# Masked attention in a two-layer language model: the turning of the sums ahead of the first pass, projections dealt to other places, the normalisation a group sooner

## Chip, cores and metric

The kernel runs on one core of one Trainium2 chip (trn2), as one launch. The metric is device time in microseconds (us) of that core; the runs of the kernel before took 3960.61 us in the median of three (3959.95 to 3973.84).

## The reference

A small language model of two layers on 16 sequences of 512 tokens, width 256, all in float32: an embedding with a spectral part, a differential attention, a mixture of 32 experts (top 1) with a shared expert, a masked ("sparse") attention, and a mixture of 16 experts (top 2). The change touches the masked attention alone:

```python
qkv = (hidden_states @ qkv_w.T + qkv_b).reshape(bsz, tgt_len, 3, H, D)      # H = 16 heads of D = 16
...
attn = jnp.einsum('bhqd,bhkd->bhqk', q, k) / jnp.sqrt(jnp.float32(D))
k_keep = max(1, int(tgt_len * SPARSITY))                                     # 204 of 512 keys
rs_t = jnp.transpose(routing_scores, (0, 2, 1))
_, top_idx = jax.lax.top_k(rs_t, k_keep)
keep = keep.at[jnp.arange(bsz)[:, None, None], jnp.arange(H)[None, :, None], top_idx].set(True)
sparse = jnp.where(keep[:, :, None, :], attn, NEG_INF)
w = jax.nn.softmax(sparse.astype(jnp.float32), axis=-1).astype(q.dtype)
out = jnp.einsum('bhqk,bhkd->bhqd', w, v)
```

The hidden state passes a layer normalisation first, and `out` is added to it.

## The kernel before

`masked_attention` (L1230) works on 64 groups G of four heads: batch b = G // 4, g = G % 4. Each engine has its own program, a Python loop over G that is written out in full, and waits on semaphores; nothing is reordered at run time. The stage issues no DMA after its first loads.

What a group needs, by the helpers of the TensorE program (L1311 to L1499):
- `gather` (L1354): one-hot products pick the 204 kept keys and values of four heads into the bank `gat`; ScalarE copies it to `kT` and `kvraw` (`put_k`, L1673).
- `turn_q` (L1342): transposes of q, as "qT1" for pass 1 and, with the negated maximum beside it, as "qT2" for pass 2; ScalarE copies each out (`copy_q`, L1669). `turn_v` (L1370): two transposes of the values; VectorE copies (`put_v`, L1537).
- `pass1` (L1378): scores with the queries on the partitions, two halves; VectorE takes the maximum of each (`maximum`, L1530).
- `pass2` (L1390): scores with the keys on the partitions, two halves of 102 keys; ScalarE takes the exponential of each (`exps`, L1680).
- `values` (L1399): products with v and a column of ones into the bank `sums`, two halves; ScalarE copies them to `sumT` (`copy_sums`, L1684); `turn_sums` (L1411) transposes them back, four transposes; VectorE divides and adds to the hidden state (`finish`, L1543).

For a coming batch, `project` (L1321) makes "X0", "X1" (transposes of the normalised x; ScalarE copies them, `copy_x`, L1665), "KV0" to "KV3" (keys and values of 128 tokens each) and "Q0", "Q1" (VectorE adds the bias and copies, L1503). The tables MIDDLE and LATE (L1238) say which of them stand in which group: MIDDLE behind `values(G, 0)`, LATE behind `pass1(G + 2, 1)`. `coming` (L1243) gives their batch.

The score tile takes four of the eight PSUM banks, so pass 1 and pass 2 of all groups share one tile, half by half. `sums` and `gat` take one each, and two `work` banks serve all turnings and projections in turn. The list `order` (L1248) numbers all uses of the work banks; use n takes bank n % 2, and TensorE's `claim` (L1314) waits before it until use n - 2 has been emptied by ScalarE (X, qT1, qT2) or by VectorE (the others):

```python
                if n >= 2:
                    wait_emptied(pe, *order[n - 2])
```

TensorE's loop is L1457 to L1499, ScalarE's L1700 to L1713: exps(G, 0), copy_sums(G - 1), copy_q("qT2", G + 1), put_k(G + 3), copy_q("qT1", G + 3), exps(G, 1), copies of x. VectorE's is L1619 to L1661: selection for G + 4 (L1524), a round of the search for the kept keys of batches 8 to 15 (26 rounds, groups 0 to 25), put_v, the first maximum of G + 2, two more selections (L1526), in some groups the statistics of the layer normalisation (L773, L777), finish(G - 1), the rest of the round, MIDDLE projections, the second maximum, the normalisation's apply (L788), LATE projections. POOL computes the power of the variance between the two (L779). Groups 26 and 27 (TURN_AT, RANK_AT) also turn and rank the kept keys of the second half of the batches.

Of the kernel before, what the change touches and what calls it, by code (L numbers as in the profile page):

```python
# [17 lines left out]
B, T, D = 16, 512, 256  # L18
V, D_EMB = 64, 179
# [178 lines left out]
NG = 4  # L198
# [1028 lines left out]
GROUPS = B * NG  # L1227


def masked_attention(nc, A, S, H):  # L1230
# [4 lines left out]
    PRO = (("X0", 0), ("X1", 0), ("KV0", 0), ("KV1", 0), ("KV2", 0), ("KV3", 0), ("Q0", 0), ("Q1", 0),  # L1235
           ("X0", 1), ("X1", 1), ("KV0", 1), ("KV1", 1), ("KV2", 1), ("KV3", 1), ("Q0", 1),
           ("qT1", 0), ("V", 0), ("qT1", 1), ("V", 1), ("qT1", 2), ("qT2", 0))
    MIDDLE = {0: ("Q1",), 1: ("X0", "X1"), 2: ("KV1",), 3: ("KV3",)}  # L1238
    LATE = {0: (), 1: ("KV0",), 2: ("KV2",), 3: ("Q0",)}
    TURN_AT = ROUNDS  # L1240
    RANK_AT = ROUNDS + 1

    def coming(G, table):  # L1243

        b = G // NG + (2 if G % NG else 1)
        return [(key, b) for key in table[G % NG]] if b < B else []

    order = list(PRO)  # L1248
    for G in range(GROUPS):
        order += [("qT2", G + 1)] * (G + 1 < GROUPS) + [("V", G + 2)] * (G + 2 < GROUPS) + [("qT1", G + 3)] * (G + 3 < GROUPS)  # L1250
        order += [("S", G - 1)] * (G > 0) + coming(G, MIDDLE) + coming(G, LATE)
        order += [("turn", 1)] * (G == TURN_AT) + [("rank", 1)] * (G == RANK_AT)
    order.append(("S", GROUPS - 1))
    number = {e: n for n, e in enumerate(order)}
# [2 lines left out]
    with ExitStack() as ctx:  # L1257
# [11 lines left out]
        qT1, qT2 = m.sb("qT1", [P, 2, T]), m.sb("qT2", [P, 2, T])  # L1269
# [41 lines left out]
        def _(pe):  # L1311
# [58 lines left out]
            def turn_v(G):  # L1370
                pe.wait_ge(kvraw_ready, G + 1)
                claim("V", G)
                for kc in range(2):
                    mm = nc.tensor.transpose(bank("V", G)[0:HALF_KEEP, kc * P:(kc + 1) * P],
                                             kvraw[:, G % 2, kc * HALF_KEEP:(kc + 1) * HALF_KEEP], ident[:, :])
                mm.then_inc(work_full, 1)
# [80 lines left out]
            for G in range(GROUPS):  # L1457
                n = min(G + 2, GROUPS)
                pe.wait_ge(max_ready, 2 * n)
                pass2(G, 0)  # L1460
                if G:
                    values(G - 1, 1)
                if G + 1 < GROUPS:
                    turn_q("qT2", G + 1)
                if G + 2 < GROUPS:
                    turn_v(G + 2)
                pe.wait_ge(exp_done, 2 * G + 1)
                if G + 2 < GROUPS:
                    pass1(G + 2, 0)
                if G + 3 < GROUPS:  # L1470
                    gather(G + 3)
                    turn_q("qT1", G + 3)
                if G + 2 < GROUPS:
                    pe.wait_ge(max_ready, 2 * G + 5)
                pass2(G, 1)
                values(G, 0)
                if G:
                    turn_sums(G - 1)
                for key, b in coming(G, MIDDLE):
                    project(key, b)  # L1480
                pe.wait_ge(exp_done, 2 * G + 2)
                if G + 2 < GROUPS:
                    pass1(G + 2, 1)
                for key, b in coming(G, LATE):
                    project(key, b)
                if G == TURN_AT:
                    pe.wait_ge(kept_ready, 2)
                    claim("turn", 1)
                    for c in range(TPB):
                        mm = turn_kept(1, c, bank("turn", 1)[:, c * P:(c + 1) * P])  # L1490
                    mm.then_inc(work_full, 1)
                if G == RANK_AT:
                    pe.wait_ge(keptT_ready, 2)
                    claim("rank", 1)
                    for c in range(TPB):
                        mm = rank(1, c, bank("rank", 1)[:, c * P:(c + 1) * P])
                    mm.then_inc(work_full, 1)
# [4 lines left out]
        def _(dve):  # L1502
# [114 lines left out]
            select(3, 3)  # L1617

            for G in range(GROUPS):  # L1619
                ahead = G // NG + 2  # L1620
                if G + 4 < GROUPS:
                    if G + 4 == GROUPS // 2:
                        dve.wait_ge(posp_ready, 2)
                    select(G + 4, 1)
                if G < ROUNDS:
                    find_round(1, G)
                if G + 2 < GROUPS:
                    put_v(G + 2)
                    maximum(G + 2, 0)
                if G + 4 < GROUPS:  # L1630
                    select(G + 4, 0)
                    select(G + 4, 3)
                if G % NG == 0 and ahead < B:
                    norm.stats(nc, dve, H, ahead)
                if G:
                    finish(G - 1)
                if G < ROUNDS:
                    take_round(1, G)
                if G == TURN_AT:
                    mark_kept(1)  # L1640
                for key, b in coming(G, MIDDLE):
                    project(key, b)
                if G + 2 < GROUPS:
                    maximum(G + 2, 1)
                if G % NG == 0 and ahead < B:
                    norm.apply(nc, dve, H, ahead, lambda t: xn[:, t, :], xn_ready)
                for key, b in coming(G, LATE):
                    project(key, b)
                if G == TURN_AT:
                    dve.wait_ge(work_full, number["turn", 1] + 1)  # L1650
                    nc.vector.tensor_copy(keptT[:, :, P:2 * P], bank("turn", 1)[:, :].rearrange("p (c r) -> p c r", c=TPB)
                                          ).then_inc(keptT_ready, 1)
                    dve.wait_ge(keptT_ready, 2)
                    dve.sem_inc(dve_emptied, 1)
                if G == RANK_AT:
                    dve.wait_ge(work_full, number["rank", 1] + 1)
                    nc.vector.scalar_tensor_tensor(posp[:, :, P:2 * P], bank("rank", 1)[:, :].rearrange("p (c r) -> p c r", c=TPB), 1.0,
                                                   keptT[:, :, P:2 * P], ALU.add, ALU.mult).then_inc(posp_ready, 1)
                    dve.wait_ge(posp_ready, 2)
                    dve.sem_inc(dve_emptied, 1)  # L1660
            finish(GROUPS - 1)  # L1661

        @block.scalar
        def _(act):
            def copy_x(key, b):  # L1665
                act.wait_ge(work_full, number[key, b] + 1)
                nc.scalar.activation(xT[:, int(key[1]), :], bank(key, b)[:, :], ACT.Copy).then_inc(act_emptied, 1)

            def copy_q(key, G):  # L1669
                act.wait_ge(work_full, number[key, G] + 1)  # L1670
                nc.scalar.activation((qT1 if key == "qT1" else qT2)[:, G % 2, :], bank(key, G)[:, :], ACT.Copy).then_inc(act_emptied, 1)

            def put_k(G):  # L1673

                act.wait_ge(gat_full, G + 1)
                nc.scalar.activation(kT[:, G % 4, :], gat[:, 0:KEEP], ACT.Identity, bias=keep_row[:, 1:2], scale=keep_row[:, 0:1]
                                     ).then_inc(kT_ready, 1)
                nc.scalar.activation(kvraw[:, G % 2, :], gat[:, 0:KEEP], ACT.Copy).then_inc(kvraw_ready, 1)

            def exps(G, kc):  # L1680
                act.wait_ge(s2_full, 2 * G + kc + 1)
                nc.scalar.activation(prob[0:HALF_KEEP, kc, :, :], score[0:HALF_KEEP, :, :], ACT.Exp, scale=HD ** -0.5).then_inc(exp_done, 1)  # L1682

            def copy_sums(G):  # L1684
                act.wait_ge(av_done, G + 1)
                nc.scalar.activation(sumT[:, G % 2, :], sums[:, :], ACT.Copy).then_inc(sum_copied, 1)

            act.wait_ge(loaded, LOADED)
            for b in range(2):
                for key in ("X0", "X1"):  # L1690
                    copy_x(key, b)
            put_k(0)
            copy_q("qT1", 0)
            put_k(1)
            copy_q("qT1", 1)
            put_k(2)
            copy_q("qT1", 2)
            copy_q("qT2", 0)

            for G in range(GROUPS):  # L1700
                exps(G, 0)
                if G:
                    copy_sums(G - 1)
                if G + 1 < GROUPS:
                    copy_q("qT2", G + 1)
                if G + 3 < GROUPS:
                    put_k(G + 3)
                    copy_q("qT1", G + 3)
                exps(G, 1)
                for key, b in coming(G, MIDDLE):  # L1710
                    if key[0] == "X":
                        copy_x(key, b)
            copy_sums(GROUPS - 1)  # L1713
# [440 lines left out]
```

## Time and profile before

| | |
|---|---|
| median of three runs | 3960.61 us (3959.95 to 3973.84) |
| the profiled execution | 3964.82 us, its span 3962.4 us |
| mean granted TensorE clock | 0.897 |
| PE busy (matmul) | 3257.1 us, 82% of the span |
| DVE busy | 1974.5 us, 50% |
| ACT busy | 1371.7 us, 35% |
| POOL busy | 1123.5 us, 28% |
| exponential of the masked attention (L1682, ACT) | 128 times, 1879 ns each |
| maximum of the masked attention (L1534, DVE) | 128 times, 1859 ns each |

PE is TensorE, DVE VectorE, ACT ScalarE. The span is what the trace covers; the execution's own time is 2.4 us longer. The shares are means over all stages of the model, and the masked attention, from 2434 to 3418 us, is one of them; what bounds it has to be read within it. Granted clock 1.00 is 2.4 GHz, 0.50 is 1.2 GHz. The ends of matmuls are modelled, so a busy PE is not PE at its peak.

### The profile page before, as it was taken

To read this page: it belongs to the slowest core of one execution; us is meant where nothing else is said; L and a number is where in the kernel's file an instruction comes from. 1 tells how busy PE (TensorE), PEld (TensorE's weight loads), DVE (VectorE), ACT (ScalarE), POOL (GpSimd) and SP (SyncE) were. 2 spreads that over 40 slices of the span, in tenths; PEclk is the share of its full clock that TensorE was granted. 3 is DMA by queue.
4 is the path that set the end of the run, shared out by engine and by line. 5 is a ranking of instruction groups with operands and counts; after the bars stand their busy time and mean duration, and the time that the engine had idled before them with its cause. 6 is when DMAs were issued, how large, how long until landed. Compare 5 with 4: busy or idle time off the path is not lost. (4 is left out here: it accounts for less than half of the span.)

```text
span 3962.4 us, 63383 instructions
## 1 busy us (share of the span) xinstructions
PE 3257.1 (82%) x22020; PEld 1906.2 (48%) x22021; DVE 1974.5 (50%) x4017; ACT 1371.7 (35%) x2079; POOL 1123.5 (28%) x1159
## 2 busy tenths in 40 slices
PE   7849999999889994067999965799999998856765
PEld 6524454454356662044666632444444444455654
DVE  2136777777444446011111146678777776462433
ACT  2225555555422221011222243244444444322322
POOL 0067777777211111500000053000000000106774
PEclk9979999999889997588999988799999998557998
DMA  0000000000030000345413121000000000305655
GB/s 19 24 0 1 1 1 1 1 1 1 1 144 0 0 0 12 127 171 177 155 45 109 45 70 53 1 1 1 1 1 1 1 1 1 166 7 196 185 174 165
DMA packets 114537, 204.42 MB, mean 52 GB/s; under 512 B 20903, under 2 KB 89094, under 8 KB 106105
## 3 DMA queue, kind: packets, MB, share of 16 engines
q1 hardware_dynamic: 62521, 114.00, 8.3%
q0 software_dynamic: 23040, 56.40, 4.6%
q10 hardware_dynamic: 28800, 31.47, 2.4%
q8 instruction: 136, 2.23, 0.2%
q14 instruction: 40, 0.33, 0.0%
HBM read 119.69 MB, written 92.84 MB: 54 GB/s over the span
## 5 line engine op out<-in xcount | busy, mean ns | idle before, releaser
L482 ACT ACTIVATE dif_prob<-dif_score 128x2048 f32<-128x2048 f32 (+1 forms) x192 | 306.2, 1595 | 309.7 <-PE dif_score L554 309.7
L442 POOL TENSOR_TENSOR dif_rr<-dif_ss,dif_rms_half_neg 128x16 f32<-128x16 f32 x128 | 386.3, 3018 | 10.0
L1682 ACT ACTIVATE ma_prob<-ma_score 102x2048 f32<-102x2048 f32 x128 | 240.5, 1879 | 359.6 <-PE ma_score L1395 359.6
L722 DVE TENSOR_TENSOR ro_hs<-ro_gs,ro_pU 128x512 f32<-128x512 f32 x96 | 66.0, 688 | 555.2 <-ACT ro_gs L692 555.2
L363 DVE RECIPROCAL dif_rden<-dif_den 128x512 f32<-128x512 f32 x64 | 214.7, 3355 | 204.2 <-PE dif_den L568 204.1
L1534 DVE TENSOR_REDUCE ma_qtok<-ma_score 128x8 f32<-128x1632 f32 x128 | 238.0, 1859 | 90.5 <-PE ma_score L1386 90.4
L450 POOL TENSOR_SCALAR_AFFINE_SELECT dif_prob<-dif_prob 128x512 f32<-128x512 f32 x256 | 182.7, 727 | 241.7 <-ACT dif_prob L482 241.7
L781 POOL TENSOR_TENSOR ma_var<-ma_mv,ma_eps 128x4 f32<-128x4 f32 x16 | 3.2, 199 | 808.7 <-DVE ma_mv L777 808.7
L648 PE MATMUL ro_pG<-ro_wgu,ro_xT 128*128 x384 | 186.6, 609 | 55.5 <-DMA ro_wgu<-in_ro_gu_dram 55.5
L568 PE MATMUL dif_o<-dif_prob,dif_v 128*32 128x512 f32 (+3 forms) x2048 | 195.8, 454 | 26.5 <-DVE dif_yh L365 21.7
L554 PE MATMUL dif_score<-dif_turned 16*128 16x512 f32 (+3 forms) x2048 | 195.4, 474 | 10.4 <-ACT dif_prob L482 8.0
L1395 PE MATMUL ma_score<-ma_qT,ma_kT 17*102 17x512 f32 x1024 | 153.0, 668 | 52.4 <-DVE ma_qtok L1534 42.6
L662 PE MATMUL ro_pD<-ro_wd,ro_hT 128*128 x768 | 183.5, 382 | 12.0 <-DMA ro_wd<-in_ro_down_dram 10.7
L568 PE MATMUL dif_den<-dif_prob,dif_ones 128*32 128x512 f32 (+3 forms) x2048 | 192.0, 445 | 0.0
L648 PE MATMUL ro_pU<-ro_wgu,ro_xT 128*128 x384 | 183.0, 599 | 0.0
L662 PEld LDWEIGHTS ro_pD<-ro_wd,ro_hT 128*128 128x128 f32 x768 | 146.8, 191 | 73.7 <-issue 58.4
L687 ACT ACTIVATE ro_xT<-ro_pT 128x256 f32<-128x256 f32 x96 | 36.8, 383 | 359.8 <-DVE ro_o L1036 216.4
L1980 POOL DMA_INDIRECT scratch_slots_x<-t_xs,t_write_slot x128 | 126.5, 988 | 111.5 <-POOLq L40 69.4
L1406 PE MATMUL ma_sums<-ma_prob,ma_v 102*32 102x512 f32 x1024 | 156.8, 688 | 0.0
L554 PEld LDWEIGHTS dif_score<-dif_turned 16*128 16x128 f32 x2048 | 87.3, 186 | 130.8 <-issue 82.8
L692 ACT ACTIVATE ro_gs<-ro_pG 128x512 f32<-128x512 f32 x96 | 57.3, 597 | 267.9 <-PE ro_pU L648 267.9
L1990 POOL DMA_INDIRECT se_g<-scratch_slots_y,t_read_slot x128 | 122.7, 958 | 95.4 <-DMA scratch_slots_y<-se_o 32.9
(303 smaller groups left out, 6559.7 us busy)
## 6 DMA issues: line engine op xcount, KB each, us to landing
ro_wgu<-in_ro_gu_dram SPq DMA_DIRECT2D x32, 1024.0 KB
ro_wd<-in_ro_down_dram POOLq DMA_DIRECT2D x32, 512.0 KB
scratch_slots_x<-rl_zeros SPq DMA_DIRECT2D x16, 1024.0 KB, 15.7
se_xt<-scratch_slots_x SPq DMA_DIRECT2D x128, 128.0 KB, 2.3
scratch_slots_y<-se_o SPq DMA_DIRECT2D x128, 128.0 KB
scratch_sorted_x<-sh_zeros SPq DMA_DIRECT2D x12, 1024.0 KB
ro_xt<-scratch_sorted_x ACTq DMA_DIRECT2D x96, 128.0 KB, 2.1
scratch_sorted_y<-ro_o ACTq DMA_DIRECT2D x96, 128.0 KB
```

Source lines behind the costliest of these rows:

```text
L363: nc.vector.reciprocal(rden[:, :], den[:, :]).then_inc(rden_ready, 1)
L442: nc.gpsimd.tensor_tensor(rr[:, c], ss[:, c], half_neg[:, :], ALU.pow).then_inc(rms_ready, 1)
L450: nc.gpsimd.affine_select(x, x, [[0, GH], [1, P]], ALU.is_ge, 0.0, base=0, channel_multiplier=-1).then_inc(masked, 1)
L482: nc.scalar.activation(prob[:, s, :, 0:WIDTH[s]], score[:, :, 0:WIDTH[s]], ACT.Exp, scale=HD ** 0.5).then_inc(exp_done, 1)
L554: mm = nc.tensor.matmul(score[:, i, off:off + n], turned[r, at.half, 2 * g + 1, kc * P:(kc + 1) * P], turned[r, at.half, 2 * g, kc * P:T], ...
L568: mm = nc.tensor.matmul(out[32 * i:32 * i + 32, kc * P:T], lhs, prob[:, s, i, off:off + n], start=kc == 0, stop=kc == 2)
L648: mm = nc.tensor.matmul(bank[k][:, 0:I], xT[:, k, c, :], w(c), start=c == 0, stop=c == 1)
L662: mm = nc.tensor.matmul(pD[k][:, 0:D], hT[:, k, c, :], w(c), start=c == 0, stop=c == NI - 1)
L1395: mm = nc.tensor.matmul(score[0:HALF_KEEP, i, :], kT[r, G % 4, kc * HALF_KEEP:(kc + 1) * HALF_KEEP], qT2[r, G % 2, :], start=True, stop=True)
L1406: mm = nc.tensor.matmul(sums[32 * i:32 * i + 32, :], v1[0:HALF_KEEP, G % 4, kc, i, :], prob[0:HALF_KEEP, kc, i, :], start=kc == 0, stop=kc ...
L1534: nc.vector.tensor_reduce(out, score[:, :, :].rearrange("p h (q k) -> p h q k", q=2)[:, :, :, 0:KEEP], AX.X, ALU.max, negate=True).then_in ...
L1682: nc.scalar.activation(prob[0:HALF_KEEP, kc, :, :], score[0:HALF_KEEP, :, :], ACT.Exp, scale=HD ** -0.5).then_inc(exp_done, 1)
```

## The change

Four edits, all in `masked_attention`. TensorE's `turn_sums(G - 1)` stands in front of the wait for the first exponential and of `pass1(G + 2, 0)`, and no longer behind `values(G, 0)`. MIDDLE and LATE deal the projections to other places: one of KV0, KV2, Q0, Q1 in each MIDDLE, and in LATE X0 and X1 (g = 0), KV1 (g = 1), KV3 (g = 2) and nothing (g = 3). Statistics and apply of the layer normalisation move from g = 0 to g = 3 of the group before (batch 2 stays in group 0). The list `order` follows, and ScalarE's copies of x go by LATE.

```diff
@@ -1235,20 +1235,21 @@
-    MIDDLE = {0: ("Q1",), 1: ("X0", "X1"), 2: ("KV1",), 3: ("KV3",)}
-    LATE = {0: (), 1: ("KV0",), 2: ("KV2",), 3: ("Q0",)}
+    MIDDLE = {0: ("Q1",), 1: ("KV0",), 2: ("KV2",), 3: ("Q0",)}
+    LATE = {0: ("X0", "X1"), 1: ("KV1",), 2: ("KV3",), 3: ()}
...
-        b = G // NG + (2 if G % NG else 1)
-        return [(key, b) for key in table[G % NG]] if b < B else []
+        b = G // NG + 2
+        events = [(key, b - (key == "Q1")) for key in table[G % NG]]
+        return [(key, c) for key, c in events if c < B]
...
-        order += [("qT2", G + 1)] * (G + 1 < GROUPS) + [("V", G + 2)] * (G + 2 < GROUPS) + [("qT1", G + 3)] * (G + 3 < GROUPS)
-        order += [("S", G - 1)] * (G > 0) + coming(G, MIDDLE) + coming(G, LATE)
+        order += [("qT2", G + 1)] * (G + 1 < GROUPS) + [("V", G + 2)] * (G + 2 < GROUPS) + [("S", G - 1)] * (G > 0)
+        order += [("qT1", G + 3)] * (G + 3 < GROUPS) + coming(G, MIDDLE) + coming(G, LATE)
@@ -1464,6 +1465,8 @@
                 if G + 2 < GROUPS:
                     turn_v(G + 2)
+                if G:
+                    turn_sums(G - 1)
                 pe.wait_ge(exp_done, 2 * G + 1)
                 if G + 2 < GROUPS:
                     pass1(G + 2, 0)
@@ -1474,8 +1477,6 @@
                 pass2(G, 1)
                 values(G, 0)
-                if G:
-                    turn_sums(G - 1)
                 for key, b in coming(G, MIDDLE):
                     project(key, b)
@@ -1617,7 +1618,8 @@
-                ahead = G // NG + 2
+                ahead = 2 if G == 0 else G // NG + 3
+                norm_now = (G == 0 or G % NG == 3) and ahead < B
@@ -1630,7 +1632,7 @@
-                if G % NG == 0 and ahead < B:
+                if norm_now:
                     norm.stats(nc, dve, H, ahead)
                 if G:
                     finish(G - 1)
@@ -1642,7 +1644,7 @@
-                if G % NG == 0 and ahead < B:
+                if norm_now:
                     norm.apply(nc, dve, H, ahead, lambda t: xn[:, t, :], xn_ready)
@@ -1707,7 +1709,7 @@
-                for key, b in coming(G, MIDDLE):
+                for key, b in coming(G, LATE):
                     if key[0] == "X":
                         copy_x(key, b)
```

## Rows read from the trace of the kernel before

**Rows 1.** Windows of groups 4-27, 28-56, 57-63: length, busy PE, PEld, DVE, ACT, POOL, PEclk

```profile
2594.94:2927.74 332.80, 311.01 (x2908) 154.52 (x2907) 262.67 (x401) 151.69 (x181) 7.23 (x12) 0.96 0.01 1
2927.74:3324.50 396.76, 368.90 (x3482) 182.35 (x3481) 285.30 (x396) 182.80 (x218) 8.44 (x14) 0.97 0.01 1
3324.50:3418.00 93.50, 79.67 (x578) 33.08 (x575) 34.33 (x42) 38.15 (x39) 0.00 (x0) 0.66 0.00 1
```

**Rows 2.** Windows of groups 21 and 22, each from its first exponential

```profile
2829.55:2843.99 14.44, 13.86 (x126) 6.64 (x127) 10.61 (x15) 7.36 (x9) 0.00 (x0) 0.88 0.01 1
2843.99:2857.37 13.38, 12.99 (x122) 5.86 (x121) 10.57 (x15) 5.97 (x8) 0.00 (x0) 1.00 0.00 1
```

**Rows 3.** Timeline of PE, group 30: start us, us, instruction, idle before

```profile
2955.73 1.12 PE L1395 MATMUL ma_score<-ma_qT,ma_kT 17*102 17x512 f32 x8
...
2958.27 0.38 PE L1374 MATMUL ma_work<-ma_ident,ma_kvraw 128*102 128x128 f32 x2
2958.85 0.97 PE L1386 MATMUL ma_score<-ma_kT,ma_qT 16*128 16x204 f32 x16 [0.20 <-ACT ma_prob L1682]
...
2961.80 1.12 PE L1395 MATMUL ma_score<-ma_qT,ma_kT 17*102 17x512 f32 x8
...
2963.85 0.66 PE L1415 MATMUL ma_work<-ma_ident,ma_sumT 128*128 128x128 f32 x4
2964.34 1.88 PE L1333 MATMUL ma_work<-ma_wkv,ma_xT 128*128 128x512 f32 x4
2966.16 0.97 PE L1386 MATMUL ma_score<-ma_kT,ma_qT 16*128 16x204 f32 x16
2967.06 1.98 PE L1333 MATMUL ma_work<-ma_wkv,ma_xT 128*128 128x512 f32 x4
2969.11 1.12 PE L1395 MATMUL ma_score<-ma_qT,ma_kT 17*102 17x512 f32 x8
```

**Rows 4.** Timeline of ACT, group 30

```profile
2956.92 1.88 ACT L1682 ACTIVATE ma_prob<-ma_score 102x2048 f32<-102x2048 f32 x1 [3.44 <-PE ma_score L1395]
2958.70 0.59 ACT L1686 ACTIVATE ma_sumT<-ma_sums 128x512 f32<-128x512 f32 x1
2959.17 0.60 ACT L1671 ACTIVATE ma_qT<-ma_work 128x512 f32<-128x512 f32 x1
```

**Rows 5.** Timeline of DVE, group 30

```profile
2961.67 1.28 DVE L1526 TENSOR_TENSOR ma_sel<-ma_iota,ma_posp 128x512 f32<-128x512 f32 x2
2964.54 0.26 DVE L1548 RECIPROCAL ma_rden<-ma_work 128x16 f32<-128x16 f32 x1 [1.60 <-PE ma_work L1415]
```

**Rows 6.** Timelines of DVE and PE, group 28 (G % 4 = 0, with the normalisation)

```profile
2933.69 1.40 DVE L773 BATCH_NORM_STATS2 ma_bn<-hidden 128x6 f32<-128x256 f32 x4
...
2935.68 0.42 DVE L1550 TENSOR_TENSOR ma_part<-ma_work,ma_rden 128x256 f32<-128x256 f32 x1
...
2939.80 1.38 DVE L788 TENSOR_SCALAR ma_xn<-hidden,ma_mv,ma_rstd 128x256 f32<-128x256 f32 x4
...
2932.63 1.12 PE L1395 MATMUL ma_score<-ma_qT,ma_kT 17*102 17x512 f32 x8
...
2939.95 1.12 PE L1395 MATMUL ma_score<-ma_qT,ma_kT 17*102 17x512 f32 x8 [1.98 <-DVE ma_qtok L1534]
```

**Rows 7.** Timeline of PE, group 27: projection and start of the rank product

```profile
2922.39 1.99 PE L1338 MATMUL ma_work<-ma_wq,ma_xT 128*128 128x256 f32 x8
2924.23 0.38 PE L1424 MATMUL ma_work<-ma_keptT,ma_strict 128*128 128x128 f32 x2
```

**Rows 8.** Windows in group 21: behind the idle time, and the three turnings

```profile
2829.40:2832.90 3.50, 3.50 (x22) 1.47 (x18) 2.61 (x4) 2.92 (x3) 0.00 (x0) 0.51 0.00 0
...
2837.80:2839.85 2.05, 1.68 (x16) 1.27 (x12) 1.29 (x5) 1.62 (x2) 0.00 (x0) 1.00 0.00 0
2839.85:2843.30 3.45, 3.38 (x25) 1.60 (x28) 2.86 (x3) 0.60 (x1) 0.00 (x0) 1.00 0.00 0
```

**Rows 9.** Timelines of PE and ACT, group 60, at half clock

```profile
3372.79 1.74 PE L1386 MATMUL ma_score<-ma_kT,ma_qT 16*128 16x204 f32 x16
...
3372.47 0.60 ACT L1671 ACTIVATE ma_qT<-ma_work 128x512 f32<-128x512 f32 x1 [0.42 <-PE ma_work L1350]
```

## Prediction

> **What bounds the kernel now.** I read the busy time of each engine in stretches of the stage, then single groups, then one group on TensorE, ScalarE and VectorE in order of time.
>
> The masked attention runs its 64 groups from 2536 to 3418 us. In the middle of it, 53 groups take 332.80 + 396.76 us, and TensorE is busy for 93% of that; the last seven take 93.50 us at a mean granted clock of 0.66 [rows 1]. Single groups repeat to the hundredth: 13.4 us in three of four, and some 14.4 in each that has G % 4 = 1, where the granted clock is 0.88 instead of 1.00 (groups 21 and 22 stand here, 14.44 and 13.38 [rows 2]).
>
> Inside one group there is one chain, through the one score tile: pass2 half 0, exponential, pass1 half 0, maximum, pass2 half 1, exponential, pass1 half 1, maximum. I cut it at the starts of TensorE's four blocks into four slots [rows 3]:
> - A, 2955.73 to 2958.85, 3.12 us. TensorE has filled up with values, one turning of q and one of v, ends 2958.65 (2958.27 + 0.38), and idles 0.20 us on the exponential. ScalarE sets the end: 2956.92 + 1.88 = 2958.80 [rows 3, 4].
> - B, to 2961.80, 2.95 us: the maximum on VectorE sets it; gather and a turning of q fit beside.
> - C, to 2966.16, 4.36 us: TensorE itself sets it. The exponential would need only 3.12. From 2963.85 the turning of the sums takes 0.49, then the projection 1.82 until pass1 starts.
> - D, to 2969.11, 2.95 us: the maximum again; the projection of 1.98 us lies beside it.
>
> The reader is to see that TensorE work is dear in C, free up to a limit in A, B and D, and that A is full to 0.20 us.
>
> **The change, part by part.**
>
> 1. *The turning of the sums goes into A, ahead of pass1 half 0.* The 0.49 us alone would exceed the idle 0.20. But the turning brings two waits. It reads what copy_sums(G-1) writes, and it claims the work bank that turning of q2 for G+1 used two events earlier, so in the new list of events it needs copy_q("qT2", G+1) too. ScalarE issues both behind exps(G, 0): the copy of the sums at 2958.70, that of q2 at 2959.17 for 0.60, done at 2959.77 [rows 4]. TensorE has no other order: pass1 half 0 is queued behind the turning. With 0.05 us from ScalarE's end to TensorE (2958.80 to 2958.85), the turning starts at 2959.82, pass1 at 2960.31 instead of 2958.85: +1.46 to 1.47 us. Nothing covers it; the maximum, pass2 half 1 and all of B shift along. At half clock, as in group 60, the copy of q2 ends at 3373.07 and pass1 had started at 3372.79 [rows 9]; the turning then takes twice 0.49, so pass1 starts near 3374.1, +1.27. Groups 1 to 61 pay it: 43 at 1.47 and 18 at 1.27 (one in four of the steady 53, group 1, and 58 to 61, where the clock is low) give 63.2 + 22.9. Groups 62 and 63 have no such claim and wait for the copy of the sums alone (2959.29 + 0.05 + 0.49, against 2958.85): 0.98 each. Together **+88.1**.
>
> 2. *C loses the turning.* Groups 2 to 56 with G % 4 other than 1 are 42: values, then one projection, as before but for 0.49: **-20.6**. In the 14 with G % 4 = 1 the two turnings of x and a wait had stood there, 2.05 us with the sums' turning [rows 8], and now one projection of 1.82 does: **-3.2**. From group 57 on C is set by the exponential; nothing is gained. The first projection in C now claims the bank of the sums' turning, so it waits for finish(G-1) on VectorE. That is free in an ordinary group: the selections end 2962.95, the reciprocal takes 0.26 [rows 5], the product 0.42 [rows 6], which makes some 2963.7 against TensorE's 2963.85. The margin is 0.1 us.
>
> 3. *The normalisation's statistics now stand ahead of finish(G-1) in groups with G % 4 = 3*, of which 13 (G = 3 to 51) have a batch left. Before, they stood in G % 4 = 0, where nothing waited for finish. In group 28 they start at 2933.69, and the product behind them ends at 2936.10, 3.47 us after pass2 half 1 at 2932.63 [rows 6]. TensorE could start its projection 2.05 us after pass2 (2961.80 to 2963.85) and now starts after 3.53: 1.48 each, **+19.2**. The apply (four instructions, 1.38 us [rows 6]) moves with it, and has the next group's selection, the copy of v and a maximum behind it on VectorE. It had them behind it before as well, one group later, and the maximum still waited for TensorE's pass1; by item 1 pass1 comes 1.47 later than that, so the move costs nothing. POOL's power has its result done between the statistics and the apply, over 4 us (2935.4 to 2939.8).
>
> 4. *X turnings and the KV projections change slots.* Two turnings of x (some 1 us, with ScalarE's copies beside, idle there) lie in D beside the maximum of 1.86; KV1 and KV3 as KV0 and KV2 did: nothing. D of G % 4 = 3 is empty, which costs nothing either by itself. The first time is different: group 0 turns x for batch 2 in its own D, while its apply comes behind the maximum: 1.3 for the apply and 1.1 for the turnings ahead of pass2, **+2.4**, once. In group 27, the rank product no longer queues behind a projection in D (2924.23 less 2922.39): **-1.8** [rows 7]. The stage issues no DMA and SP has nothing moved.
>
> 5. *The clock.* Before, TensorE idles 1.98 us in D of G % 4 = 0 [rows 6], and the clock falls to 1.2 GHz behind it once in four groups (0.51 from 2829.40 on [rows 8]), which makes 14.44 of a group that would take 13.15 or so: 1.3 us, 13 times. Idle of 0.20 never lowers it. Now that gap holds turnings, but the same gap opens in D of G % 4 = 3, so I keep 13 falls. New are idle times of 1.17 us in every A and of 1.42 in C of G % 4 = 3. No row has such a length whole. Bounds: like 0.20, nothing; like 1.98, a fall each. For the 13 of 1.42 I take half, 13 x 1.3 / 2 = **+8**; for the shorter ones nothing, and keep the fall for the rivals.
>
> The turnings bear on this: the 2.05 us from 2837.80 hold only turnings and a wait, and the granted clock stays at 1.00 there and in the projections after [rows 8]. The Trainium skill (TensorE: Matmul & The Clock Gate, Part 4: PE-mode transpose) says a transpose doesn't count as a busy array in the way a product does. By that rule A would look idle from the turning of q2 on, the clock would fall in nearly each group, and the sum would come to some 134 instead of 92; the row speaks against it, without excluding it.
>
> **Sum:** 88.1 - 20.6 - 3.2 + 19.2 + 2.4 - 1.8 + 8 = 92 us. The profiled execution has a span of 3962.4 in 3964.8; the median of the runs is 3960.6, 4 lower, and I add to that: **4053 us**.
>
> **The rivals.**
> - *The clock falls in A as well.* If 1.17 us of idle suffices, 40 more groups hold a fall, at 1.06 each (14.44 less 13.38): +42, **4095**. For it: each 1.98 us gap is followed by a fall, and the last seven groups, with a gap in each, take 93.5 us. Against: the turnings with 0.37 us of wait leave the clock whole. Chance 0.24.
> - *Only the copy of the sums binds*, because the claim on the bank is met earlier than I read: item 1 becomes 0.98 each, 30 less: **4023**. The written order of ScalarE speaks against. With it I count a clock that falls less often (13 x 1.3 = 17 less: 4036). Chance 0.09.
> - *The turning is covered in A* (the other side): the one mechanism is that the sums' and q2's copies are done while the exponential still holds pass1, and the 0.20 us of idle takes most of the 0.49. Item 1 becomes 0 to 0.29 each; at 0, the sum is -20.6 - 3.2 + 19.2 + 2.4 - 1.8 = -4, **3957**. It decides at 0.07 us a group: above that the kernel is slower. ScalarE's rows show the copies behind the exponential, so 0.05, of which 0.02 for a clock that falls less often besides (17 less, 3940).
> - *Forecast*, stall of 1.47 a group, 0.62.
>
> **How the numbers follow.** A measurement of this kernel can tell about 0.5% from no change, 20 us. The low end 4019 takes no fall of the clock (17 less), none of the 8, and 0.15 less per A (9). The high end 4115 takes in the rival of A with 1.5 us a fall. Slower by over 0.5% (above 3980) is 0.95, the same 0.03, faster 0.02.
>
> **What would show it.** Right: pass1 half 0 follows four turnings of the sums, and the wait before these names ScalarE's copy of q2, in 61 groups; A 4.6 us, B 2.95, C 3.87, D 2.95, so groups of 14.4 and one in four of 15.8; the projection of Q0 waits for VectorE's product. Wrong: A near 3.1 to 3.4 us; idle before pass1 ended by the exponential; or a mean granted clock under 0.9 from group 4 to 56, which would be the first rival.

## The result, and the profile after

The changed kernel takes 4118.57 us in the median of four runs (4114.58 to 4121.99), the kernel before 3960.28 in four: a ratio of 1.0392, 95% interval 1.0367 to 1.0418. That is 158 us slower, where 92 were forecast, and 3.6 us above the range. The profiled execution took 4114.58 us, its span is 4112.7, 150 more than before.

Windows over the stage, columns as in [rows 1]: groups 4 to 27, 28 to 56 and 57 to 63, then groups 11 to 14 one by one, each from its first exponential.

```profile
2598.16:3003.24 405.08, 360.16 (x2908) 177.14 (x2909) 262.18 (x400) 152.28 (x181) 7.23 (x12) 0.84 0.00 1
3003.24:3464.62 461.38, 399.01 (x3482) 196.38 (x3481) 280.72 (x384) 182.64 (x218) 7.23 (x12) 0.90 0.00 1
3464.62:3566.80 102.18, 81.78 (x582) 34.58 (x577) 34.98 (x45) 38.20 (x39) 0.00 (x0) 0.66 0.00 1
...
2717.17:2734.26 17.09, 13.70 (x122) 7.10 (x121) 13.18 (x27) 6.08 (x7) 1.21 (x2) 0.84 0.01 1
2734.26:2756.15 21.89, 20.57 (x130) 10.73 (x132) 10.32 (x14) 7.37 (x10) 0.00 (x0) 0.58 0.00 1
2756.15:2770.76 14.61, 13.15 (x122) 5.89 (x121) 9.93 (x15) 5.97 (x8) 0.00 (x0) 1.00 0.01 2
2770.76:2785.36 14.60, 13.14 (x122) 5.88 (x121) 10.56 (x15) 5.96 (x7) 0.00 (x0) 1.00 0.00 1
```

A group at full clock takes 14.61 us, against 13.38 [rows 2]. But the granted clock over groups 4 to 56, 0.96 and 0.97 before, is 0.84 and 0.90 now, and group 12 needs 21.89 us at 0.58. The stall and the clock are two different losses, and both have to be read.

One group at full clock, 14, in the timeline of PE:

```profile
2771.62 0.66 PE L1351 MATMUL ma_work<-ma_ident,ma_qtok 128*128 128x128 f32 x4
2772.11 0.38 PE L1375 MATMUL ma_work<-ma_ident,ma_kvraw 128*102 128x128 f32 x2
2773.75 0.63 PE L1416 MATMUL ma_work<-ma_ident,ma_sumT 128*128 128x128 f32 x4 [1.26 <-ACT ma_qT L1673]
2774.31 0.97 PE L1387 MATMUL ma_score<-ma_kT,ma_qT 16*128 16x204 f32 x16
...
2777.26 1.12 PE L1396 MATMUL ma_score<-ma_qT,ma_kT 17*102 17x512 f32 x8
2778.31 1.06 PE L1407 MATMUL ma_sums<-ma_prob,ma_v 102*32 102x512 f32 x8
2779.31 1.98 PE L1334 MATMUL ma_work<-ma_wkv,ma_xT 128*128 128x512 f32 x4
2781.22 0.97 PE L1387 MATMUL ma_score<-ma_kT,ma_qT 16*128 16x204 f32 x16
```

and of ACT:

```profile
2770.76 1.88 ACT L1684 ACTIVATE ma_prob<-ma_score 102x2048 f32<-102x2048 f32 x1 [5.04 <-PE ma_score L1396]
2772.54 0.58 ACT L1688 ACTIVATE ma_sumT<-ma_sums 128x512 f32<-128x512 f32 x1
2773.01 0.60 ACT L1673 ACTIVATE ma_qT<-ma_work 128x512 f32<-128x512 f32 x1
```

The turning of the sums (L1416) waits 1.26 us, and what ends the wait is ScalarE's copy of q2 (L1673, done at 2773.61), as the claim on the work bank had it; pass1 (L1387) stands behind. In [rows 3] pass1 started 0.58 after the turning of v; here it is 2.20, so A is 1.62 longer. C, from 2777.26 to 2781.22, is 3.96 against 4.36. The waits of groups 4 to 56 (total us, times, longest), and the stall behind the statistics in group 7 (timeline of PE):

```profile
PE ma_work L1416 <- ACT ma_qT L1673: 55.2, 53, 1.3
```

```profile
2659.17 1.97 PE L1339 MATMUL ma_work<-ma_wq,ma_xT 128*128 128x256 f32 x8 [1.51 <-DVE ma_part L1551]
```

The clock around group 12, in windows: the idle time in D of group 11, what follows, and the next D.

```profile
2730.20:2732.10 1.90, 0.00 (x0) 0.00 (x0) 1.86 (x2) 0.00 (x0) 0.00 (x0) 0.99 0.00 0
2732.40:2752.80 20.40, 20.05 (x118) 9.79 (x115) 9.08 (x16) 6.29 (x7) 0.00 (x0) 0.51 0.00 1
2752.90:2758.00 5.10, 4.01 (x34) 1.91 (x30) 4.31 (x4) 2.94 (x4) 0.00 (x0) 1.00 0.00 0
```

The 1.98 us of idle is the same as before in length. But behind it the clock stays at 1.2 GHz for some 20.4 us, with TensorE busy nearly all the time (20.05 of 20.40 us), where in group 21 before it was low for 3.5 ([rows 8]).

### The profile page after: what moved, and what is told of

The parts are those of the page before. It is cut to its first block and busy times, and to the rows that moved or that the text cites. A ratio compares the mean times of both kernels' runs of the same rounds, so it can differ in the third digit from the quotient of the medians.

```text
span 4112.7 us, 63383 instructions
## 1 busy us (share of the span) xinstructions
PE 3337.3 (81%) x22020; PEld 1943.8 (47%) x22021; DVE 1972.4 (48%) x4017; ACT 1372.0 (33%) x2079; POOL 1124.6 (27%) x1159
## 5 line engine op out<-in xcount | busy, mean ns | idle before, releaser
L1396 PE MATMUL ma_score<-ma_qT,ma_kT 17*102 17x512 f32 x1024 | 170.4, 740 | 59.7 <-DVE ma_qtok L1535 53.1
L1387 PE MATMUL ma_score<-ma_kT,ma_qT 16*128 16x204 f32 x2048 | 142.5, 398 | 7.9 <-ACT ma_prob L1684 4.5
```

What stands on the lines that cost most here:

```text
L1396: mm = nc.tensor.matmul(score[0:HALF_KEEP, i, :], kT[r, G % 4, kc * HALF_KEEP:(kc + 1) * HALF_KEEP], qT2[r, G % 2, :], start=True, stop=True)
```

## Experiments

Theory 1: the loss is the stall of 1.62 us in A, plus a clock lowered by the idle times that the new order leaves, in A and in D of G % 4 = 3. Theory 2, by experiment: the new tables and the sooner normalisation bring the loss, or it is not idle time that lowers the clock. All times are medians, with the ratio to the kernel before on the same chip, which took 3963.15 beside e1 to e4, 3962.64 beside e5 to e8 and 3967.46 beside e9 and e10. "Groups 4 to 55" is from the profile of each.

| kernel | us | ratio, 95% interval | groups 4 to 55, us | clock there |
|---|---|---|---|---|
| before | 3960.28 | | 716.2 | 0.96 |
| the change | 4118.57 | 1.0392 [1.0367, 1.0418] | 849.9 | 0.88 |
| e1_turn_alone | 4080.93 | 1.029 [1.0262, 1.0318] | 819.2 | 0.90 |
| e2_deals_alone | 3986.77 | 1.0056 [1.004, 1.0073] | 746.0 | 0.92 |
| e3_stats_behind | 4091.49 | 1.0314 [1.0272, 1.0357] | 815.9 | 0.91 |
| e4_turn_behind_pass1 | 3993.86 | 1.0083 [1.0051, 1.0115] | 734.0 | 0.97 |
| e5_fill_A | 4076.28 | 1.0288 [1.0263, 1.0313] | 811.2 | 0.95 |
| e6_fill_D | 4066.40 | 1.027 [1.0245, 1.0295] | 794.7 | 0.97 |
| e7_fill_both | 4055.44 | 1.0242 [1.0217, 1.0267] | 792.0 | 0.98 |
| e9_deals_filled | 3949.59 | 0.9955 [0.9938, 0.9972] | 698.3 | 1.00 |
| e8_q1_late | 3924.97 | 0.99 [0.9873, 0.9928] | 681.6 | 1.00 |
| e10_tail_filled | 3905.98 | 0.9849 [0.9825, 0.9872] | 681.8 | 1.00 |

### Which edit brings the loss

**The turning alone**, on the kernel before (the order list is edited as in the change):

```diff
+                if G:
+                    turn_sums(G - 1)
                 pe.wait_ge(exp_done, 2 * G + 1)
...
                 values(G, 0)
-                if G:
-                    turn_sums(G - 1)
```

> The kernel before with the turning of the sums moved ahead of pass1 half 0 (and its place in the order list), old tables, old place of the normalisation. Theory 1 (the turning's waits on ScalarE make A 4.6 us, and the idle time they leave lowers the clock): A 1.62 longer in 61 groups (+99), 2 for the last two, C 0.40 shorter in 42 groups (-17) and 0.5 in 14 (-7), and the stall behind the statistics now in G % 4 = 0, since Q1 claims the sums' bank there (1.57 x 14, +22): +99 at full clock, and 10 to 50 for the clock: 4070 to 4110 us. Theory 2 (the new deal and the sooner normalisation bring the loss, the turning little): under 4010 us.

4080.93: theory 1. The one edit brings 118 us where all four bring 158; A is 4.59 us between exponential and maximum wherever the clock is full, 2.97 before. With the 24 us of the next run the two parts make 142; the rest comes only where they stand together.

**The rest alone**: the change, with the turning and the order list as they were (the same edit backwards).

> The changed kernel with the turning of the sums back behind the first half of the values; new tables and new place of the normalisation stay. Theory 1: C is 4.2 us in every group (0.26 more in 14 groups, +4), the first turnings of x +2, the rank product -2, no stall behind the statistics, the 1.98 us of idle in D of G % 4 = 3 lowers the clock as that of G % 4 = 0 did before: 3955 to 3975 us. Theory 2: 4060 us or more, with the long stretches of low clock behind D of G % 4 = 3 still there.

3986.77, 24 us more than the kernel before beside it (3963.15), and between the two forecasts. A and C are as theory 1 said (2.97 and 4.2 us at full clock). But behind the idle D of G % 4 = 3 the clock stayed low for longer than behind that of G % 4 = 0 before; group 12 and the one after it:

```profile
2708.69:2729.38 20.69, 19.73 (x130) 10.34 (x134) 11.11 (x14) 7.39 (x10) 0.00 (x0) 0.60 0.00 0
2729.38:2742.76 13.38, 12.98 (x122) 5.86 (x121) 9.92 (x15) 5.97 (x8) 0.00 (x0) 1.00 0.01 2
```

So I had mis-sized what an idle D costs in its new place. That it is the clock and nothing else in the tables was tested by filling it:

```diff
-    LATE = {0: ("X0", "X1"), 1: ("KV1",), 2: ("KV3",), 3: ()}
+    LATE = {0: ("X0", "X1"), 1: ("KV1",), 2: ("KV3",), 3: ("F",)}
...
-                elif key[0] == "K":
+                elif key[0] in "KF":
                     for k in range(2):
                         mm = nc.tensor.matmul(out[:, :], xT[:, k, c * P:(c + 1) * P], wkv[:, k, :], start=k == 0, stop=k == 1)
...
+                if key == "F":
+                    nc.vector.tensor_copy(spare[:, b:b + 1], bank(key, b)[:, 0:1]).then_inc(dve_emptied, 1)
+                    return
```

with c = 3 for "F", which repeats KV3's products; VectorE copies one column of them to a tile that nothing reads.

> e2_deals_alone (turning of the sums at its old place, new tables, new place of the normalisation) with D of G % 4 = 3 filled by a repeat of KV3's products. Theory 1: what the new tables lost against the kernel before was the clock alone, so groups 4 to 55 take 13.4 us each, 698 in place of 746, and the kernel, without the fall that the kernel before has once in four groups, is faster than it: 3930 to 3950 us. Theory 2 (something else in the new tables costs): 3965 us or more.

3949.59, and groups 4 to 55 in 698.32 us, as written. With more work on TensorE the kernel is 37 us faster than without, and faster than the kernel before.

**The statistics behind finish(G-1)** on VectorE, else the change:

```diff
-                if norm_now:
-                    norm.stats(nc, dve, H, ahead)
                 if G:
                     finish(G - 1)
+                if norm_now:
+                    norm.stats(nc, dve, H, ahead)
```

> The changed kernel with the statistics of the normalisation behind finish(G-1) on VectorE. Theory 1: C of G % 4 = 3 falls from 5.38 to 3.81 in 13 groups, 20 us less: 4098 us, 15 either way for a clock that falls in another pattern. Theory 2 (the 1.4 us of idle there is what brings the long low stretches behind): they go too, and it is under 4070 us.

4091.49: 27 us less, within theory 1's bound. C of G % 4 = 3 is 3.85 in the mean, 4.64 in the change: 10 us over 13 groups, not the 20 expected, as in seven of them C was only 4.00. There the low clock had made B 1.38 longer and VectorE was done with the statistics sooner within C. Long low stretches stay (one of 20, two of 17 us), so the idle time in C is not what they need to start.

**The turning behind pass1 half 0**, where its waits are met:

```diff
                 if G + 2 < GROUPS:
                     pass1(G + 2, 0)
+                if G:
+                    turn_sums(G - 1)
                 if G + 3 < GROUPS:
                     gather(G + 3)
```

> The changed kernel with the turning of the sums directly behind pass1 half 0, where its waits are met. Theory 1: A back to 2.97 between exponential and maximum, B 0.4 longer (+23 in all), C 0.40 shorter but for the stall behind the statistics (+15 to 20, 13 groups), so +20 to +25 at full clock; without the idle time in A the clock falls no more than before: 3970 to 4000 us. Theory 2 (new deal and normalisation bring the loss): 4060 us or more.

3993.86. One position later in the queue takes 125 us off the change. A is back at 2.97, B is 3.62 (0.52 more, 0.4 expected), C 3.81, and 4.85 behind the statistics in G % 4 = 3, where the stall stays.

### What lowers the clock

**Filling A**: turn_v does each of its transposes five times.

```diff
                 for kc in range(2):
-                    mm = nc.tensor.transpose(bank("V", G)[0:HALF_KEEP, kc * P:(kc + 1) * P],
-                                             kvraw[:, G % 2, kc * HALF_KEEP:(kc + 1) * HALF_KEEP], ident[:, :])
+                    for _ in range(REPEAT_V):
+                        mm = nc.tensor.transpose(bank("V", G)[0:HALF_KEEP, kc * P:(kc + 1) * P],
+                                                 kvraw[:, G % 2, kc * HALF_KEEP:(kc + 1) * HALF_KEEP], ident[:, :])
```

> The changed kernel with each of the two transposes of turn_v done five times over (same result), which fills 1.0 of the 1.26 us that TensorE idles in A and waits for nothing new. Theory 1 (idle time lowers the clock, in A too): the short falls in B of G % 4 = 1 and 3 (4.48 instead of 3.10 us, about 18 of them) go, the long ones behind the empty D of G % 4 = 3 stay: 4075 to 4100 us. Theory 2 (it is not the idle time that lowers the clock): 4118 us within 10, or more where the added transposes run at half clock.

4076.28: 42 us less with 512 more transposes. B is 3.10 in all of groups 4 to 55, so no fall of the clock follows A's idle time any more; in the change 14 of these groups had one (B 4.48). These 14 account for at most 14 x 1.38 = 19 us. Falls behind C and D stay, but no low stretch is over 6.8 us now, where the change had up to 20.5. So the filling of A also shortened the stretches behind D, which theory 1 had not said.

**Filling D** of G % 4 = 3, with "F" as above, else the change.

> The changed kernel with a third use of a work bank in D of G % 4 = 3, where KV3's four products are done once more (their result is not used), beside the maximum. Theory 1: the 1.98 us of idle there bring the long low stretches, and these go: A, B and C of G % 4 = 0 back to 4.59, 3.10 and 3.81: 45 to 60 us less, 4060 to 4075 us, the falls in B of G % 4 = 1 and 3 left. Theory 2: 4118 us within 10.

4066.40. The low stretches that are left, 12 in groups 4 to 55, have 3.4 us each: 11 behind A, four of these in G % 4 = 2, and one behind C. **Both fillings:**

> Both fillings at once. Theory 1: nearly no low clock from group 4 to 55, where the groups then take 14.6, 14.6, 14.6 and 16.2 us, 780 us in place of 850: 4048 us, 10 either way. What is left over the kernel before is the price of the waits at full clock. Theory 2: 4118 us within 10.

4055.44. A is 4.59 or 4.60 in every group, as in the timeline of PE in group 15 with both fillings:

```profile
2766.42 0.66 PE L1352 MATMUL ma_work<-ma_ident,ma_qtok 128*128 128x128 f32 x4
2766.91 1.26 PE L1377 MATMUL ma_work<-ma_ident,ma_kvraw 128*102 128x128 f32 x10
2768.56 0.63 PE L1418 MATMUL ma_work<-ma_ident,ma_sumT 128*128 128x128 f32 x4 [0.39 <-ACT ma_qT L1678]
2769.12 0.97 PE L1389 MATMUL ma_score<-ma_kT,ma_qT 16*128 16x204 f32 x16
```

The turning starts 2.14 us after that of q2, 2.13 in group 14 of the change: the filling has taken the place of idle time and the stall is what it was. Groups 4 to 55 take 792, 12 more than expected, since the 1.51 us of idle in C of G % 4 = 3 still lowers the clock in seven of twelve groups (C 6.31 in the mean of the twelve, 5.37 at full clock).

### A version that beats both

The empty D of the kernel before is at G % 4 = 0, where Q1 stands in C. On the kernel before:

```diff
-    MIDDLE = {0: ("Q1",), 1: ("X0", "X1"), 2: ("KV1",), 3: ("KV3",)}
-    LATE = {0: (), 1: ("KV0",), 2: ("KV2",), 3: ("Q0",)}
+    MIDDLE = {0: (), 1: ("X0", "X1"), 2: ("KV1",), 3: ("KV3",)}
+    LATE = {0: ("Q1",), 1: ("KV0",), 2: ("KV2",), 3: ("Q0",)}
```

> The kernel before with one entry of its tables changed: Q1 stands in LATE of G % 4 = 0 (the empty D) and no longer in MIDDLE. Theory 1 (C is TensorE's by what stands in it, an empty D costs through the clock): C of G % 4 = 0 falls from 4.21 to 2.97, 15 times, -19; the idle time that lowered the clock once in four groups is gone, 13 x 1.3, -17: 3920 to 3935 us, less some 5 where the selection and the normalisation on VectorE come late. Theory 2 (the falls of the clock have another cause): C alone, 3940 to 3950 us.

3924.97. C of G % 4 = 0 is 2.97 from group 28 on and 3.3 before, where VectorE's rounds of the search come in. Group 44 in the timeline of PE: behind the sums' turning, pass1 waits for the exponential and no longer for a projection, and Q1 fills D.

```profile
3124.15 0.66 PE L1415 MATMUL ma_work<-ma_ident,ma_sumT 128*128 128x128 f32 x4
3125.22 0.97 PE L1386 MATMUL ma_score<-ma_kT,ma_qT 16*128 16x204 f32 x16 [0.42 <-ACT ma_prob L1682]
3126.12 1.99 PE L1338 MATMUL ma_work<-ma_wq,ma_xT 128*128 128x256 f32 x8
3128.17 1.12 PE L1395 MATMUL ma_score<-ma_qT,ma_kT 17*102 17x512 f32 x8
```

Last, "F" in LATE of groups 57 to 62 of that kernel, which have no projection left:

```diff
+    LAST = GROUPS - 7
...
+        if table is LATE and LAST <= G < GROUPS - 1:
+            return [("F", G)]
```

> e8_q1_late, and in D of groups 57 to 62, where no projections are left, KV3's four products on the last x once more (result not used). Theory 1: the idle time in D lowers the clock there too, and without it these groups take 12.2 us instead of 15.8: 3900 to 3912 us. Theory 2 (the short work of the last groups is what lowers the clock, with the gap or without it): 3925 us within 6.

3905.98. From group 56 to the last exponential, first without and then with the filling (windows of the two kernels):

```profile
3273.27:3376.53 103.26, 88.45 (x692) 38.44 (x691) 43.83 (x52) 42.86 (x45) 0.00 (x0) 0.72 0.00 1
```

```profile
3270.57:3358.70 88.13, 80.06 (x716) 35.04 (x716) 44.80 (x58) 41.67 (x45) 0.00 (x0) 0.94 0.00 1
```

24 more products, 15.1 us less: the clock is 0.94 instead of 0.72.

## Why the prediction was wrong

The direction, the stall and its cause were right; the size was wrong, in the main by the price that the clock was given.

1. *The turning in A*: the mechanism as forecast, wait and releaser included. Its size was 1.62 instead of 1.47: the turning starts 0.14 us after the copy, not 0.05, and pass1 0.56 behind it, not 0.49. Over the 52 groups from 4 to 55 that is 8 us more. At half clock A grew by 1.44 (6.47 less 5.03, group 60), where the sum had 1.27; its own figures, 3374.1 less 3372.79, give 1.31. No run gave the turning a bank of its own, so what the claim alone costs is an estimate: ScalarE's copy of the sums was done at 2773.12 in group 14, 0.49 before that of q2.
2. *C*: 0.40 shorter, not 0.49; the projection behind products takes 1.91 to pass1's start, behind transposes it took 1.82. 5 us more, with the 0.14 instead of 0.23 in G % 4 = 1.
3. *Statistics ahead of finish*: at full clock 1.56 a piece in C (5.37 less 3.81), forecast 1.48, in four of the twelve groups from 7 to 51. In seven others a fall in B covered most of it (C 4.00), and in one the clock fell in C itself (7.02).
4. *First turnings of x*: D of group 0 is 5.90 us against 4.03, forecast +2.4. Groups 0 to 3 take 66.7 us, 59.3 before: group 0 has 1.4 of the difference, group 3 with its stall and a fall in D 3.7.
5. *The clock, the step that failed.* "Now that gap holds turnings, but the same gap opens in D of G % 4 = 3, so I keep 13 falls", at 1.3 us each. The gap was the same and the price was not. At full clock groups 4 to 55 would take 40 x 14.61 + 12 x 16.16 = 778 us; they take 850, so 72 are the clock's. Before, by the same reckoning (39 x 13.38 + 13 x 13.12, which is such a group without a fall in e8, + 2.4 for groups 26 and 27 = 695), it was 21. The difference is 51 us where the sum had 8. The clock was low for 212 us of groups 4 to 55 in the change and for 55 before. e6 puts the larger part on the idle D: filled, it gives back 55 us in these groups (850 to 795). e5 gives back 39 by filling A, and both fillings together 58, so the two losses overlap.

The price of 1.3 was also too low for the kernel before. It was taken from the common case, group 21, and behind the same gap two of the 13 groups took much longer, 5 and 29 (windows of the kernel before), where the clock was low for 10.2 and 6.8 us:

```profile
2608.84:2625.71 16.87, 16.43 (x126) 8.11 (x130) 10.11 (x14) 7.50 (x10) 0.00 (x0) 0.73 0.01 1
2941.13:2956.92 15.79, 15.35 (x126) 7.98 (x125) 9.35 (x12) 7.27 (x9) 0.00 (x0) 0.78 0.00 1
```

The first rival was partly right: behind idle time of 1.26 us in A the clock falls in 14 groups, all of G % 4 = 1 or 3 (B 4.48 instead of 3.10). The rival had 40 such groups at 1.06 us; it had the count too high, the price of one too low, and missed the long stretches. That its total, 4095, lies nearer to the measured time than the forecast is therefore in part luck. The mean granted clock under 0.9, named as its sign, is there (0.87 from group 4 to 56), but the falls behind D lower it as well. The high end of the range took 40 falls at 1.5 us, which makes 4113 and not 4115. The rivals with a smaller stall are excluded by the rows of A.

The rule on transposes (the Trainium skill, TensorE: Matmul & The Clock Gate, Part 4: PE-mode transpose) is not borne out here: in e5 the idle time was filled with transposes alone, and the falls behind A went, with B 3.10 in all 52 groups from 4 to 55.

**What stays open** is why a gap of 1.98 us is followed by 3.4 us of low clock in one place and by up to 20.5 in another. The traces show a regularity, read from the gaps of 2 us in D, groups 4 to 55, in the kernel before, the change and e1 to e5. Where the clock fell 0.84 to 1.18 us behind the gap's end, it was low for 3.4 us, all 21 times. Where it fell sooner, it was low for 6.8 to 20.5 us, all 39 times; where later, for 3.4 to 17. In the kernel before 11 of 13 falls came in that stretch of time, in the change 1 of 12, and 10 came sooner. So the price goes with the moment of the fall, in both kernels alike. What sets that moment is not known, no run moved a gap in time and nothing else, and behind nine of these gaps in e3, e4 and e5 the clock did not fall at all.

## What to carry to other kernels

An instruction moved ahead of the critical one brings all its waits with it, those on a buffer's earlier use too: look up in each other engine's order where these are met, before counting its duration. On TensorE, idle time beside a wait isn't free: ask where each gap of over a microsecond lies after the move, and put real work in it before anything else is tuned. And a price read from one gap is no price for the next: read every gap of its kind in the trace, here 13, take the spread as the bounds, and widen them where the gap moves.

## What the runs showed of the hardware

- With TensorE busy for 20.05 of 20.40 us the granted clock stayed at 0.5 in group 12 of the change nearly to the end of that window; it rose behind Q1's products.
- The low stretch behind gaps of 2 us in D had 3.4 to 20.5 us. It had 3.4 each time that the clock fell 0.84 to 1.18 us behind the gap's end.
- Repeated work whose result is not used made the kernel faster four times over: 512 transposes by 42 us (e5), 14 KV projections by 52 (e6) and by 37 (e9, against e2), and 24 products at the end by 19 (e10, against e8).
- Behind idle time of 1.26 us in A the clock fell in some groups and not in others of the same kind, 14 of 40 in the change (none of G % 4 = 2) and 11 of 52 in e6 (four of G % 4 = 2); 0.97 us (D of G % 4 = 0 in the change) was never followed by a fall within 2.5 us.
